# Norm statistics of row pairs, one norm moved between engines, and a reordered last edge stage in a four-layer graph network

## What was changed

The mean and the squared deviations of two rows come from one `bn_stats` that reads the two rows alternately, since that instruction gives its moments for even and odd elements apart; `bn_aggr` falls away everywhere, and its division goes into the instruction that adds epsilon. In the node stage the second norm moves from ScalarE to VectorE, with the relu taken by the PSUM copy after the transpose. In the last edge stage the memsets go to VectorE at the stage's start, the loads begin ahead of the softmax's end, and the matmul that needs no carried row is issued apart from the one that does, in PSUM banks that alternate from tile to tile. `PLAN` has new figures throughout.

```diff
+def moments(st):
+
+    return st.rearrange("p h (b s) -> p (h b) s", s=3)
+
+def pair_stats(dve, st, x, pairs):
+
+    for h in range(pairs):
+        last = dve.bn_stats(st[:, h, :], x[:, 2 * h:2 * h + 2, :].rearrange("p b n -> p n b"))
+    return last
...
@@ dense_first (dense_second, the edge stages alike)
-                for j in range(TG):
-                    last = dve.bn_stats(at(ST, u)[:, j, :], at(layer_in[k], u)[:, j, :])
-                last.then_inc(bn_ready[k], 1)
+                pair_stats(dve, at(ST, u), at(layer_in[k], u), TG // 2).then_inc(bn_ready[k], 1)
...
-                for j in range(TG):
-                    last = dve.bn_aggr(at(MV, u)[:, j, :], at(ST, u)[:, j, :])
-                last.then_inc(stats_ready[k], 1)
...
-                dve.tensor_scalar(at(VE, u)[:, :], at(MV, u)[:, :, 1], EPS, None, ALU.add).then_inc(var_ready[k], 1)
+                dve.tensor_scalar(at(VE, u)[:, :], moments(at(ST, u))[:, :, 2], 1.0 / D, EPS, ALU.mult, ALU.add)\
+                    .then_inc(var_ready[k], 1)
...
+        def norm1(u):
+            ST, VE, RS, NM = small[1]
+            dve.wait_ge(rstd_ready[1], u + 1)
+            past(dve, turned[1], u + 1 - len(H[1]))
+            layer_norm(dve, at(X1, u), moments(at(ST, u))[:, :, 1:2], at(RS, u), at(H[1], u), TG).then_inc(h_ready[1], 1)
...
-                act.activation(at(HT[k], u)[:, :, :], PS[k][:, :, :], ACT.Copy).then_inc(ht_ready[k], 1)
+                act.activation(at(HT[k], u)[:, :, :], PS[k][:, :, :], ACT.Relu if k == 1 else ACT.Copy)\
+                    .then_inc(ht_ready[k], 1)
...
@@ gather_last
+    @fl.on("vector")
+    def _(dve):
+        yield start
+        for tile in first_rows:
+            last = dve.memset(tile[0:1, :, :], 0.0)
+        last.then_inc(zeroed, 1)
+        dve.memset(src4[0:1, :, :], 0.0).then_inc(zeroed, 1)
...
-        pool.memset(src4[0:1, :, :], 0.0).then_inc(zeroed, 1)
...
@@ layer3_second
-    PZ = fl.ps("pz", [Q, TG, D], 2)
+    PZ = fl.ps("pz", [Q, 2, TG, D], 2)
...
-        yield plan[0]
-        ready(sp)
         sp.wait_ge(zeroed, 1)
...
-        for tile in GO + XH:
-            last = pool.memset(tile[0:1, :, :], 0.0)
-        last.then_inc(zeroed, 1)
...
+        def own_part(j):
+            def stage(u):
+                t = TG * u + j
+                pe.wait_ge(mb_ready, u + 1)
+                past(pe, c_ready, t - 1)
+                if j == 0:
+                    past(pe, y_ready, u + 1 - 2)
+                pe.matmul(at(PZ, u)[:, j % 2, j // 2, :], e.sel[:, t, :], at(MB, u)[:, j, :], start=True, stop=False)
+            return stage
+
         def zsum(j):
...
-                pe.matmul(at(PZ, u)[:, j, :], e.sel[:, t, :], at(MA, u)[:, j, :], start=True, stop=False)
-                pe.matmul(at(PZ, u)[:, j, :], e.sel[:, t, :], at(MB, u)[:, j, :], start=False, stop=True)\
+                pe.matmul(at(PZ, u)[:, j % 2, j // 2, :], e.sel[:, t, :], at(MA, u)[:, j, :], start=False, stop=True)\
                     .then_inc(z_done, 1)
```

More of the change, by code:

```diff
@@ L60, in upto, with layer_norm, layer_shift @@
         self.eng.wait_ge(self.sem, self.base + n)
-def layer_norm(chain, x, mv, rs, h, tiles):
+def layer_norm(dve, x, mean, rs, h, tiles):
     for j in range(tiles):
-        last = chain.eng.tensor_scalar(h[:, j, :], x[:, j, :], mv[:, j, 0:1], rs[:, j:j + 1],
-                                       ALU.subtract, ALU.mult)
-    return last
-def layer_shift(eng, nm, mv, rs):
-    return eng.scalar_tensor_tensor(out=nm[:, :], in0=mv[:, :, 0], scalar=-1.0, in1=rs[:, :],
-                                    op0=ALU.mult, op1=ALU.mult)
+        last = dve.tensor_scalar(h[:, j, :], x[:, j, :], mean[:, j, :], rs[:, j:j + 1], ALU.subtract, ALU.mult)
+    return last
+def layer_shift(eng, nm, mean, rs):
+    return eng.scalar_tensor_tensor(out=nm[:, :], in0=mean, scalar=-1.0, in1=rs[:, :], op0=ALU.mult, op1=ALU.mult)
 def norm_rows(act, out, x, rs, nm):
@@ L258 @@
 PLAN = {
-    "dense_first": (115.6, 11.13, {
[6 rows of a table removed]
-    "map": (54, 5),
[L267 to L270, removed]
[7 rows of a table removed]
-        "norm2": 75.47, "keep": 68.36, "store": 92.45,}),
-    "dense_second": (29.1, 8.99, {
-        "load": 0.00, "stats": 0.88, "aggr": 3.08, "var": 5.06, "rstd": 21.55, "shift": 9.51, "norm": 11.69,
[6 rows of a table removed]
[L287 to L291, removed]
[5 rows of a table removed]
+    "dense_first": (106.5, 11.08, {
[5 rows of a table added]
+        "map": 21.49,}),
+    "map": (54, 5),
+    "p0": (99.6, 22.15, {
+        "gs0": 0.00, "gs1": 7.05, "gs2": 10.13, "gs3": 16.01, "gd0": 7.61, "gd1": 14.24, "gd2": 15.27, "gd3": 20.70,
+        "stats": 34.26, "roots": 39.84, "norm_dst": 43.70, "norm": 46.70, "tr": 53.44, "turn": 58.22,
+        "mm_src": 58.92, "save_src": 64.12, "mm_dst": 67.66, "save_dst": 74.69, "keep": 57.39, "store": 90.52,}),
[7 rows of a table added]
+        "norm2": 77.08, "keep": 71.48, "store": 97.71,}),
+    "dense_second": (40.8, 8.72, {
+        "load": 1.11, "stats": 0.00, "var": 2.35, "rstd": 14.28, "shift": 9.61, "norm": 10.52, "xh": 32.79,
+        "tr": 17.39, "turn": 17.73, "mm3": 20.78, "c1z": 21.36, "c1": 28.98, "mm4": 31.50, "g": 31.99, "l4": 47.43,
+        "final": 50.95, "keep4": 69.40, "keep": 74.92,}),
[4 rows of a table added]
+        "keep_x": 42.65, "keep_h": 52.17, "keep_xh": 58.13,}),
+    "p3": (307.0, 8.74, {
+        "load": 3.03, "g0": 0.00, "g1": 4.09, "g2": 9.02, "g3": 16.27, "bn": 7.13, "nm": 9.08, "norm": 6.42,
+        "tr0": 11.29, "turn0": 11.41, "tr1": 14.54, "turn1": 13.97, "mm": 19.20, "save": 22.18, "keep": 24.45,
+        "store": 37.03,}),
[5 rows of a table added]
     "g4": 0.0,
     "q4": (155.0, 0.35, 1.5),
[4 rows of a table removed]
[4 rows of a table added]
 }
@@ L403, in run @@
     nc.all_engine_barrier(sem_only=True)
+def moments(st):
[4 more added lines that the diff above has]
+    return last
 def norm_stages(flow, units_of, layers, NQ):
-    return {k: [flow.sb(f"{n}{k}", [P, TG] + d, NQ) for n, d in (("st", [6]), ("mv", [2]), ("ve", []), ("rs", []),
-                                                                ("nm", []))] for k in layers}
+    return {k: [flow.sb(f"{n}{k}", [P] + d, NQ) for n, d in (("st", [TG // 2, 6]), ("ve", [TG]), ("rs", [TG]),
+                                                            ("nm", [TG]))] for k in layers}
 def dense_first(nc, w, e, x_dram, t2_dram, t3_dram):
@@ L466, in rstd @@
         def rstd(k):
-            ST, MV, VE, RS, NM = small[k]
+            ST, VE, RS, NM = small[k]
             def stage(u):
@@ L535, in _ @@
         yield from paced(groups, plan, [
-            (norm(0), "norm0"), (turn(0), "turn0"), (s0, "s0"), (norm(1), "norm1"), (turn(1), "turn1"), (z1, "z1"),
+            (norm(0), "norm0"), (turn(0), "turn0"), (s0, "s0"), (turn(1), "turn1"), (z1, "z1"),
             (norm(2), "norm2"), (turn(2), "turn2"), (z2, "z2")])
@@ L593, in stage, with var @@
                     dve.wait_ge(layer_in_ready[k], u + 1)
-                past(dve, stats_ready[k], u + 1 - NQ)
-                for j in range(TG):
-                    last = dve.bn_stats(at(ST, u)[:, j, :], at(layer_in[k], u)[:, j, :])
-                last.then_inc(bn_ready[k], 1)
-            return stage
-        def aggr(k):
-            ST, MV, VE, RS, NM = small[k]
+                past(dve, (shift_ready[0], h_ready[1], shift_ready[2])[k], u + 1 - NQ)
+                pair_stats(dve, at(ST, u), at(layer_in[k], u), TG // 2).then_inc(bn_ready[k], 1)
+            return stage
+        def var(k):
+            ST, VE, RS, NM = small[k]
             def stage(u):
                 dve.wait_ge(bn_ready[k], u + 1)
-                past(dve, shift_ready[k], u + 1 - NQ)
-                for j in range(TG):
-                    last = dve.bn_aggr(at(MV, u)[:, j, :], at(ST, u)[:, j, :])
-                last.then_inc(stats_ready[k], 1)
[L609 to L615, removed]
                 past(dve, rstd_ready[k], u + 1 - NQ)
-                dve.tensor_scalar(at(VE, u)[:, :], at(MV, u)[:, :, 1], EPS, None, ALU.add).then_inc(var_ready[k], 1)
+                dve.tensor_scalar(at(VE, u)[:, :], moments(at(ST, u))[:, :, 2], 1.0 / D, EPS, ALU.mult, ALU.add)\
+                    .then_inc(var_ready[k], 1)
             return stage
         def shift(k):
-            ST, MV, VE, RS, NM = small[k]
+            ST, VE, RS, NM = small[k]
             def stage(u):
@@ L657, in _ @@
         yield from paced(groups, plan, [
-            (stats(0), "stats0"), (aggr(0), "aggr0"), (var(0), "var0"), (shift(0), "shift0"), (y0, "y0"), (x1, "x1"),
-            (stats(1), "stats1"), (aggr(1), "aggr1"), (var(1), "var1"), (shift(1), "shift1"), (x2, "x2"),
-            (stats(2), "stats2"), (aggr(2), "aggr2"), (var(2), "var2"), (shift(2), "shift2"), (l2, "l2"), (x3, "x3")])
+            (stats(0), "stats0"), (var(0), "var0"), (shift(0), "shift0"), (y0, "y0"), (x1, "x1"),
```

(127 more changed lines are left out.)

19 lines of the change are left out of this document (8 added, 11 removed), and 53 rows, old and new, of the table PLAN.

## What the kernel has to compute

```python
def _layernorm(x, axis=-1, eps=1e-05):
    m = jnp.mean(x, axis=axis, keepdims=True)
    v = jnp.var(x, axis=axis, keepdims=True)
    return (x - m) / jnp.sqrt(v + eps)
...
    h = jnp.maximum(_layernorm(x, axis=-1), 0.0)
    x = x + _L0_gnn_ref(h, ...)      # attention, 4 heads, sigmoid gate
    h = jnp.maximum(_layernorm(x, axis=-1), 0.0)
    x = x + _L1_gnn_ref(h, ...)      # edge sums, two-layer MLP
    h = jnp.maximum(_layernorm(x, axis=-1), 0.0)
    x = x + _L2_gnn_ref(h, ...)      # neighbour mean, linear, leaky relu
    h = jnp.maximum(_layernorm(x, axis=-1), 0.0)
    x = x + _L3_gnn_ref(h, ...)      # two attention convolutions (4 heads x 64, then 1 x 128)
    return x
```

## Baseline

| | before |
|---|---|
| time, median of 3 runs | 2743.69 us (2742.85 to 2744.0) |
| profiled execution | 2738.81 us, span 2737.1 us |
| busy: TensorE, VectorE, ScalarE, GpSimd | 78%, 72%, 62%, 63% |
| 140 to 400 us: TensorE, VectorE, ScalarE, GpSimd of 260 us | 232.96, 252.40, 250.22, 223.76 |
| 1500 to 2000 us, of 500 us | 427.81, 406.48, 312.56, 284.83 |
| 2000 to 2250 us, of 250 us | 250.00, 150.56, 142.76, 62.62 |
| granted clock, 2345 us to the end | 0.50 |
| gather of the third stage, chain of waits | 100 issues of 1.21 us, last at 2502.05 us |
| ahead of its edge chain, chain of waits | memsets of `l_go` and `l_xh` 1.46 and 1.41 us, load of `l_go` 2.57 us |

### One profiled run, no edit

How to read it: one execution, slowest core, us unless ns; L and a number is a source line. 1 busy time by engine, 2 the same in 40 slices (tenths; PEclk the granted TensorE clock), 3 DMA queues, 4 the chain that set the end, 5 groups by cost and what they waited for, 6 DMA issues and landing times. The chain is left out here.

```text
span 2737.1 us, 46190 instructions
## 1 busy us (share of the span) xinstructions
PE 2139.9 (78%) x12041; PEld 1501.4 (55%) x12041; DVE 1979.6 (72%) x7969; ACT 1707.3 (62%) x4144; POOL 1714.9 (63%) x1444
## 2 busy tenths in 40 slices
PE   2698988887789999986889799977799999000565
PEld 2466666665566666654666577754466666000454
DVE  5699999988888887976999897769766654002332
ACT  0699999997678887865777677754455654000121
POOL 0888888858788888638776688723333210774566
PEclk9799999998899999998999999998899999555555
DMA  1244444433355454435776466632344432111332
GB/s 38 87 145 150 136 152 137 141 123 71 75 130 145 135 147 126 141 129 155 222 217 211 152 191 188 185 123 87 125 129 136 132 122 84 33 42 26 93 101 74
DMA packets 232952, 344.59 MB, mean 126 GB/s; under 512 B 68279, under 2 KB 86224, under 8 KB 232691
## 3 DMA queue, kind: packets, MB, share of 16 engines
q1 hardware_dynamic: 178291, 303.36, 35.5%
q0 software_dynamic: 54400, 38.30, 7.1%
HBM read 161.91 MB, written 179.95 MB: 125 GB/s over the span
## 5 line engine op out<-in xcount | busy, mean ns | idle before, releaser
L80 ACT ACTIVATE da_h<-da_x,da_nm,da_rs 128x128 f32<-128x128 f32 x1176 | 477.5, 486 | 74.6 <-DVE da_nm L73 74.3
L472 POOL TENSOR_TENSOR da_rs<-da_ve,half 128x4 f32<-128x4 f32 x294 | 327.9, 1122 | 100.8 <-DVE da_ve L617 96.7
L716 POOL TENSOR_TENSOR db_rs<-db_ve,half 128x4 f32<-128x4 f32 x98 | 142.0, 1449 | 304.5 <-DVE db_ve L797 303.7
L596 DVE BATCH_NORM_STATS2 da_st<-da_x 128x6 f32<-128x128 f32 x1176 | 248.7, 278 | 6.1 <-DMA da_x<-in_x_dram 3.3
L552 PE MATMUL da_p<-ident,da_h 128*128 128x128 f32 x1176 | 182.1, 287 | 71.2 <-ACT da_h L80 66.5
L101 PE MATMUL db_pa<-w,db_c1t 128*128 128x130 f32 x1568 | 237.2, 295 | 0.0
L768 PE MATMUL db_pa<-db_ht,w 128*128 128x512 f32 x392 | 200.7, 637 | 22.0 <-ACT db_ht L736 22.0
L86 DVE SCALAR_TENSOR_TENSOR db_c1t<-db_c1z 128x1024 f32<-128x1024 f32 x98 | 126.4, 1290 | 121.1 <-ACT db_c1z L743 119.4
L101 PEld LDWEIGHTS db_pa<-w,db_c1t 128*128 128x128 f32 x1568 | 198.5, 197 | 24.9 <-issue 2.3
L552 PEld LDWEIGHTS da_p<-ident,da_h 128*128 128x128 f32 x1176 | 142.0, 147 | 115.1 <-ACT da_h L80 102.2
L80 ACT ACTIVATE db_h<-db_x,db_nm,db_rs 128x128 f32<-128x128 f32 x392 | 161.1, 486 | 66.2 <-DVE db_nm L73 66.0
(11 more groups left out here) (341 smaller groups left out, 6072.3 us busy)
## 6 DMA issues: line engine op xcount, KB each, us to landing
t<-db_g SPq DMA_DIRECT2D x97, 260.0 KB
da_x<-in_x_dram SPq DMA_DIRECT2D x98, 256.0 KB, 3.6
db_x<-t SPq DMA_DIRECT2D x98, 256.0 KB
t<-da_h SPq DMA_DIRECT2D x97, 256.0 KB
t<-da_x SPq DMA_DIRECT2D x97, 256.0 KB, 2.4
out_dram<-db_out SPq DMA_DIRECT2D x97, 256.0 KB
l_x<-dst_rows SPq DMA_DIRECT2D x50, 224.0 KB
third<-p_vs SPq DMA_DIRECT2D x25, 448.0 KB
```

What stands on the lines that cost most here:

```text
L80: last = act.activation(out[:, j, :], x[:, j, :], ACT.Relu, bias=nm[:, j:j + 1], scale=rs[:, j:j + 1])
L472: pool.tensor_tensor(at(RS, u)[:, :], at(VE, u)[:, :], w.half[:, 0:TG], ALU.pow).then_inc(rstd_ready[k], 1)
L596: last = dve.bn_stats(at(ST, u)[:, j, :], at(layer_in[k], u)[:, j, :])
L716: pool.tensor_tensor(at(RS, u)[:, :], at(VE, u)[:, :], w.half[:, 0:TG], ALU.pow).then_inc(rstd_ready, 1)
```

## On the chip

Faster: a run takes 2.6% less time than it did.

The kernel after the change takes 2671.02 us (median; 2668.03 to 2675.3) against 2743.27 us before: a ratio of 0.9741, 95% interval 0.9722 to 0.9761, or 72 us less. The profiled execution, one run of each kernel, spans 2673.6 us against 2737.1, 63.5 us less.

A forecast was written before the change was run, and what follows sets the result against it. Bounds: GpSimd's scatters in the third stage, TensorE in the second and, after VectorE's and ScalarE's relief, in the first. Savings of 43 + 15 + 12 = 70 us gave 2,674 us, between 2,630 and 2,712.

The forecast's parts named there:

- 43 us from the third stage: Third stage: 27 us from the shorter edge chain plus 16 us from memsets and first load ahead of it.
- 15 from the first: First stage: VectorE loses about 0.5 us of 10 per group, ScalarE four activations; 15 us taken of the stage's 1,290.
- 12 from the second: Second stage: TensorE 100% busy from 2000 to 2250 us, 86% before, so a shorter norm chain gives only 12 us.
- GpSimd's scatters, 1.49 us each: Third stage: GpSimd scatters each tile for 1.19 + 0.30 us, so a group of four takes 6.0 us, not less.
- The 16 us ahead of the chain: Third stage: 10.9 us memset leaves GpSimd before the gather; small memsets and first load, 5.4 us, go beneath the softmax.
- The chain's own 27 us: Third stage's edge chain: a group of four tiles falls from 7.1 to 6.0 us, 25 x 1.1 = 27 us.
- TensorE, 90% busy there, bounds what follows: First stage: TensorE limits the gain from VectorE's and ScalarE's lost work, so only 15 us is taken.
- The terms named for it: First stage, VectorE per group: 12 aggregates of 0.084 us go, 12 statistics of 0.21 become 6 of 0.34, four norms of 0.28 added.
- The way to slower: Alternating read at half rate, 0.6 us each: first two stages lose about 100 us, kernel 2,800 us; chance of slower 0.07.

## Review

### Why the prediction was right in its sum, and wrong in two of its three terms

The forecast was 70 us less, 2,674 us; measured were 72 us less, 2,671 us. It summed 43 us from the third stage, 15 from the first and 12 from the second. The traces have 37.8, 39.8 and minus 12.8: an underestimate of 25 us and an overestimate of 25 us cancel. That the total came out so near is luck.

**The cause of the gain.** Two things make the kernel 2.6% faster. The third stage fell from 400.6 to 362.8 us, the same within 2 us in the seven traces that have the change there. The first stage fell from 1170.0 to 1130.2 us, and the paired statistics by themselves account for most of that: with the pairs kept, the second norm back on ScalarE and the first stage's old order, that stage took 1135.0 us and the kernel 2676.5. What the moved norm with its new order adds is not clear of the noise: the ratios to before are 0.9773 without it and 0.9741 with it, with intervals that overlap, and one and the same first stage took 1130.2 us in one trace and 1122.0 in another. The new order of the second stage gave 12.8 us away: with the old order put back there alone, that stage took 1101.6 us again and the kernel 2648.73.

**Third stage, 43 us forecast: the mechanism was right, one size was off.** It said that the chain from tile to tile would fall to 1.2 us a tile and GpSimd's scatters, 1.49 us each, become the limit. The carry, ScalarE's copy of row 0 from one tile's sum for the next, follows the one before after 1.20 us instead of 1.64 within a group of four, and from its first scatter on GpSimd waits 0.3 us for the chain, where it had waited 31.2. The 16 us ahead of the chain came as said (11.1 and 5.4). The chain's own 27 us were 21.3. The mis-sized term is the scatter: it is 1.266 + 0.30 = 1.57 us in the mean, which makes 8 us over 100 tiles, as one in five starts while VectorE runs an operation and takes 1.25 to 1.70 us instead of 1.19. These stretches are read from the trace; no run undid them one by one.

**First stage, 15 us forecast: the step that failed is "TensorE, 90% busy there, bounds what follows".** The forecast took about 0.5 us of work a group from VectorE, 50 us over 98 groups, and cut that to 15 on TensorE's account. But TensorE was waiting. In the front of the stage, ahead of the first edge sum, it went from 354 to 380 busy us in 400. Behind that sum the change as a whole gained nothing (485.1 us before, 487.8 after), but the pairs alone gained 19.6 us, and TensorE went from 375 to 387 busy us in 400, while its mean granted clock rose from 0.97 to 1.00. Where VectorE gets more work back, the time comes back: with the statistics taken row by row again and the norm left on VectorE, the first stage took 1225.7 us with VectorE 96% busy, and in front a group took 15% longer with 15% more work on VectorE.

The size of VectorE's saving, 0.5 us forecast and 0.6 measured (9.6 to 9.0), was luck too. The terms named for it, 1.01 and 0.48 us saved on aggregates and statistics and 1.12 spent on norms, come to 0.37. In the trace the first two are 1.18 together, with a paired statistic at 0.38 us instead of 0.34, and the norm takes 1.14. Most of the saving, 0.48 us a group, is from the pairs of the edge part that runs beside the node stage, which the sum leaves out.

**Second stage, 12 us forecast: the step that failed is the one left out, the new order.** That a shorter norm chain gives little there was the right reading; it gives nothing (1101.6 us against 1101.7 with the old order). The reason given, that TensorE bounds the stage, no run tests. The new planned times stand in no term of the sum. They cost 12.8 us here, and in the first stage they decide even more: the same work in the order made for the norm on ScalarE took 1215.3 us, and the norm on ScalarE in the order made for VectorE 1277.4, against 1130.2 and 1135.0 where order and placement match.

**The way to slower** (the alternating read at half rate, 0.6 us) did not come: 256 elements of two rows read in turn, 512 bytes apart, take 0.38 us, 128 in a row 0.21.

What stays open: which place in the period makes the mismatched orders slow, why the new order costs the second stage its 12.8 us, and whether the kernel before with an order of its own made anew would have gained without the pairs; the last was not tried.

### What to carry to other kernels

A planned order and the placement of work on engines are one choice: the same work in an order made for another placement cost 85 us in one case here and 142 in the other. So judge a moved operation only with an order made for it, and try the operation that saves work outright by itself, for it may carry the gain. An engine that is 88 to 94% busy need not be the bound of its stage: TensorE, 88% busy in one stretch and 94% in another, did 8% and 7% more matmuls in the same time once VectorE had less to do. Where stages follow one another, compare them one by one; a total that comes out right can hide two errors.

### What was not expected of the hardware

The scatter's issue on GpSimd, 1.19 us alone, lengthens where it starts while VectorE runs an operation over 126x512 elements. Timeline of the kernel after, GpSimd:

```profile
2589.28 1.19 POOL L2352 DMA_INDIRECT out_dram<-l_out,e_row  x1 [0.31 <-issue]
2590.78 1.69 POOL L2352 DMA_INDIRECT out_dram<-l_out,e_row  x1 [0.30 <-issue]
2592.77 1.19 POOL L2352 DMA_INDIRECT out_dram<-l_out,e_row  x1 [0.30 <-issue]
```

and VectorE:

```profile
2589.51 0.69 DVE L2433 TENSOR_TENSOR l_out<-l_xh,l_l 126x512 f32<-126x512 f32 x1 [3.99 <-DMA out_dram<-l_out,e_row]
2590.12 0.68 DVE L2413 TENSOR_TENSOR l_ma<-src,sm_src 126x512 f32<-126x512 f32 x1
2590.72 0.68 DVE L2420 TENSOR_TENSOR l_mb<-l_go,sm_own 126x512 f32<-126x512 f32 x1
2591.32 0.69 DVE L84 SCALAR_TENSOR_TENSOR l_l<-l_y 126x512 f32<-126x512 f32 x1
```

The second scatter starts 0.06 us into the operation of L2420 and takes 0.50 us more than the third, which overlaps none. The first overlaps two such operations as well, but began ahead of them, and takes 1.19 us. Over the stage a scatter that starts 0.05 us into such an operation takes 1.69 or 1.70 us, 0.24 us into it 1.50 and 0.35 us into it 1.40; three that start only 0.02 us into one lose nothing. The mean over all 100 is 1.266 us. The Trainium skill's page "SBUF — State Buffer" (section "SBUF: two separate sides") says that VectorE and GpSimd share a pair of ports under an exclusive lock, and that a VectorE operation with two SBUF inputs can hold it against a GpSimd operation that reads SBUF if it starts first. The 1.69 against 1.19 us agrees with that; no run here isolates it.
